# Feed-forward stage: the chosen path's mask comes through DRAM by broadcasting loads, and VectorE applies it one chunk later

## The chip, the cores and the metric

The kernel runs on one core of one Trainium2 chip. Its time is device microseconds from launch to end; of a kernel several runs are made, and the median counts. One execution was also profiled, instruction by instruction.

## What is computed

The whole kernel is one transformer layer over x of shape (8, 1024, 256), in float32: causal attention with 16 heads, a layer norm, and then the feed-forward part, which the change touches. Its core is

```python
x_mixed = _mix(x, mix_kernel)                                  # three-tap mix along the sequence
h = jnp.einsum('bsd,pdm->bspm', x_mixed, W1) + b1              # 9 paths, 64 hidden each
stacked_paths = jnp.einsum('bspm,pmd->bspd', h, W2) + b2
scores = jnp.tanh(x_mixed @ Wo1 + bo1) @ Wo2 + bo2
idx = jnp.argmax(scores, axis=-1)
weights = jax.nn.one_hot(idx, P, dtype=stacked_paths.dtype)
collapsed = jnp.einsum('bspd,bsp->bsd', stacked_paths, weights)
return _layernorm(x + collapsed, gamma, beta)                  # and one more x + ..., layer norm outside
```

Each token keeps one path of nine. The kernel does not pick rows: it multiplies the hidden values of all nine paths by a mask of zeros and ones, and sums all paths in one accumulated product with W2.

## The kernel before

The program has three stages that follow one another: projection, attention, and the feed-forward stage (`feed_stage`, from line 1096), which occupies about the last 375 us of the span. Some leftovers of attention (scaling and storing the last batches' attention outputs) still run in the first turns of the feed-forward stage, on POOL (`add_tiles`, lines 708 and 712).

**Turns.** The feed-forward stage walks through 8 batches of 2 chunks of 512 tokens: 16 turns, numbered n = 0 to 15 here; c = 0 is an even turn and c = 1 an odd one. Every engine has its own hand-written program for a turn, in order, and they are tied by semaphores. The start of a turn is here the first matmul of its hidden layer on PE.

**PE in a turn.** It makes the hidden layer of chunk n in five blocks of 128 rows (`hidden(i)`, line 1576, 4 recorded passes each, 20 in all; the first block holds path 8 in its lower half and the input of the scores in its upper half). After two blocks come the nine scores (line 1589). In odd turns two groups of 8 transposes of the next batch's x (line 1545) lie between the later blocks. Then come the outputs of the chunk **before**, n-1, in four tiles of 128 tokens (`output`, line 1555, 10 passes each), with the transposed choice of chunk n (line 1603) behind the first of them. Five matmuls of chunk n's choice with a fixed 0/1 matrix `widen` (line 1613) spread the choice over 128 rows each in PSUM: these are the mask products. They lie between the output tiles, and they share three PSUM banks, so the fourth and fifth wait until VectorE has used up an earlier one.

**ACT in a turn.** It copies the hidden blocks with their bias out of PSUM into `hid` (lines 1361 to 1368), in odd turns also the transposed x and the first tap of the mix for the next batch; then it copies the choice (lines 1383 and 1386), writes the results of chunk n-2 (`end`, line 1350), and in even turns normalizes half of the next batch (line 1328), the other half in the odd turn.

**VectorE (DVE) in a turn.** First comes the second half of adding x1 to the outputs of chunk n-2 (line 1462, at the end of the turn before in its program), then `finish` of n-2 (statistics and a scaled difference, lines 1410 to 1474), then `choose` of n (six small operations, 1437 to 1449, of which the last one releases the transposes on PE), `finish_rest` of n-2 (1482, 1410 to 1418). In even turns the statistics of the next batch follow (line 1410 on `f_aw`), in odd turns the other two taps of the mix (four operations over 1024 columns, lines 1427 and 1430; PE's next turn waits for the last of them). Then the first `add_x1` of chunk n-1, the five mask multiplications of chunk n (`keep_hidden`, line 1457: mask in PSUM times `hid` into `hm`), and the second `add_x1`.

**POOL** takes the reciprocal roots (line 1263) and adds beta to a chunk (`add_beta`, line 1274, one operation of some 2.4 us per turn). **SP** loads the next batch and stores the results.

After the last turn PE makes the four output tiles of chunk 15, and VectorE, POOL and ACT finish it.

## Time and profile before

| what | us |
|---|---|
| median of 3 runs | 1441.96 (1439.29 to 1444.13) |
| the profiled execution's own time | 1445.97 |
| span of that execution | 1444.3 |
| PE busy | 1378.4 (95% of the span) |
| DVE busy | 1090.4 (75%) |
| ACT busy | 971.8 (67%) |
| POOL busy | 428.2 (30%) |
| feed-forward stage: first hidden matmul of turn 0, of turn 2, of turn 14 | at 1072.08, 1112.27, 1377.13 |
| end of the span after the start of chunk 15's outputs | 1444.3 - 1418.2 = 26.1 |

Times inside the span are counted from its start. A row of the timeline gives a start, a duration, the engine, the line of the kernel, the output and inputs, and in square brackets for how long the engine was idle before it and which instruction ended that. Matmuls overlap in their records, so the distance from one start to the next, not the duration, is what a pass costs.

### The profile page before, as it was taken

What the parts mean: (1) busy time and instruction counts of PE and PEld (TensorE: products, weight loads), DVE (VectorE), ACT (ScalarE), POOL (GpSimd) and SP (SyncE); (2) the same over time, 40 slices, a digit from 0 to 9 for tenths busy, and PEclk for the clock granted to TensorE, in tenths of its full rate; (3) what the DMA queues carried; (4) which work ended last, traced back from release to release, by engine and by line L of the source; (5) the groups of instructions that cost most, each with busy time, mean ns of one, the idle gap of its engine ahead of it and who ended that gap; (6) DMA issues with size and microseconds to landing.
All of it is one profiled execution on the core that took longest, in us unless ns stands there. A gap on an engine that the chain in (4) does not pass through costs nothing. (4 is left out here: it accounts for less than half of the span.)

```text
span 1444.3 us, 25144 instructions
## 1 busy us (share of the span) xinstructions
PE 1378.4 (95%) x8234; PEld 671.0 (46%) x8282; DVE 1090.4 (75%) x2647; ACT 971.8 (67%) x2121; POOL 428.2 (30%) x561
## 2 busy tenths in 40 slices
PE   7999889999999999999999999999889999999994
PEld 4665443343434343343344343333235666656653
DVE  4224667888888888888888888888335888878875
ACT  4665437887888888878778788888755554545632
POOL 3443222111133133133133133142232542212312
PEclk9999999999999999999999999999999999999997
DMA  8898754322753943843844943944525421110001
GB/s 228 262 296 287 227 179 153 110 87 69 187 98 89 198 95 100 188 95 111 185 97 119 173 104 107 180 111 111 84 73 98 80 74 59 59 44 29 16 29 44
DMA packets 166752, 178.20 MB, mean 123 GB/s; under 512 B 26397, under 2 KB 135784, under 8 KB 166632
## 3 DMA queue, kind: packets, MB, share of 16 engines
q1 hardware_dynamic: 158184, 168.31, 46.0%
q10 hardware_dynamic: 8448, 8.39, 1.8%
q8 instruction: 63, 1.03, 0.3%
q14 instruction: 57, 0.47, 0.1%
HBM read 109.79 MB, written 66.06 MB: 122 GB/s over the span
## 5 line engine op out<-in xcount | busy, mean ns | idle before, releaser
L979 ACT ACTIVATE a_probs<-a_ps_s 128x512 f32<-128x512 f32 (+3 forms) x1536 | 661.1, 495 | 162.5 <-PE a_ps_s L1084 133.8
L176 DVE CUSTOM_DVE_ANT_0 h_space<-a_ps_m,a_causal 128x768 f32<-128x768 f32 (+4 forms) x624 | 524.1, 887 | 82.3 <-PE a_ps_m L150 78.2
L1084 PE MATMUL a_ps_s<-s_qs,s_ks 99*128 99x512 bf16 (+3 forms) x1536 | 408.7, 328 | 7.6 <-ACT a_probs L979 4.2
L150 PE MATMUL a_ps_m<-s_ks,s_qs 96*128 96x512 bf16 (+3 forms) x1440 | 343.1, 325 | 5.0 <-DVE a_mx L176 2.9
L929 POOL TENSOR_SCALAR_AFFINE_SELECT a_probs<-a_probs 128x512 f32<-128x512 f32 x256 | 163.9, 640 | 606.9 <-ACT a_probs L979 605.5
L1041 PE MATMUL a_ps_o<-a_probs,s_vq 128*32 128x512 f32 (+3 forms) x3072 | 302.7, 496 | 1.3 <-ACT a_o_sb L958 1.2
L1084 PEld LDWEIGHTS a_ps_s<-s_qs,s_ks 99*128 99x128 bf16 x1536 | 137.3, 96 | 343.4 <-ACT a_probs L979 242.0
L150 PEld LDWEIGHTS a_ps_m<-s_ks,s_qs 96*128 96x128 bf16 x1440 | 131.1, 98 | 61.6 <-DVE a_mx L176 6.6
L1555 PE MATMUL f_ps_o<-f_w,f_hm 128*128 128x256 f32 (+1 forms) x640 | 151.5, 385 | 0.9 <-DVE f_y L1462 0.9
L1555 PEld LDWEIGHTS f_ps_o<-f_w,f_hm 128*128 128x128 f32 (+1 forms) x640 | 121.4, 192 | 27.6 <-issue 8.4
L1041 PEld LDWEIGHTS a_ps_o<-a_probs,s_vq 128*32 128x32 f32 x3072 | 72.6, 109 | 109.5 <-issue 93.7
L545 PE MATMUL p_ps_qk<-p_x_t,p_wqk 128*128 128x512 f32 x256 | 120.0, 598 | 0.1
L359 POOL TENSOR_TENSOR h_space<-p_rest,h_space 128x512 bf16<-128x512 f32 x64 | 73.6, 1156 | 141.8 <-ACT h_space L440 141.7
L397 DVE TENSOR_TENSOR p_rest<-p_ps_qk,h_space 128x512 f32<-128x512 f32 x64 | 44.1, 690 | 87.8 <-ACT h_space L436 78.5
L1263 POOL TENSOR_TENSOR f_rs_b<-f_ve_b,f_half 128x4 f32<-128x4 f32 x32 | 35.0, 1094 | 227.4 <-DVE f_ve_b L1418 227.3
L176 DVE CUSTOM_DVE_ANT_0 a_aw_sb<-a_ps_m,a_causal 128x768 f32<-128x768 f32 (+4 forms) x96 | 80.6, 887 | 17.4 <-PE a_ps_m L150 16.8
L436 ACT ACTIVATE h_space<-p_ps_qk 128x512 bf16<-128x512 f32 x64 | 38.2, 597 | 62.6 <-PE p_ps_qk L545 62.5
L1361 ACT ACTIVATE f_hid<-f_ps_h,f_bias 128x512 f32<-128x512 f32 x64 | 44.0, 687 | 52.5 <-PE f_ps_h L1576 51.6
L1576 PE MATMUL f_ps_h<-h_space,f_w 128*128 128x512 f32 x160 | 76.8, 625 | 0.0
L1366 ACT ACTIVATE f_hid<-f_ps_h,f_bias 64x512 f32<-64x512 f32 x16 | 10.9, 682 | 94.3 <-PE f_ps_h L1576 94.3
L1576 PE MATMUL f_ps_h<-f_xm,f_w 128*128 128x512 f32 x160 | 72.3, 595 | 0.0
L545 PEld LDWEIGHTS p_ps_qk<-p_x_t,p_wqk 128*128 128x128 f32 x256 | 47.4, 192 | 40.2 <-issue 34.8
(138 smaller groups left out, 1315.5 us busy)
## 6 DMA issues: line engine op xcount, KB each, us to landing
qk_parts<-h_space SPq DMA_DIRECT2D x64, 384.0 KB, 4.0
s_qs<-qk_parts SPq DMA_DIRECT2D x192, 128.0 KB, 2.8
s_ks<-qk_parts SPq DMA_DIRECT2D x192, 128.0 KB, 2.8
s_vq<-v_rows SPq DMA_DIRECT2D x32, 448.0 KB, 4.8
f_x_in<-in_L_attn_x_dram ACTq DMA_DIRECT2D x16, 512.0 KB, 6.7
heads_out<-a_o_sb SPq DMA_DIRECT2D x128, 64.0 KB
f_x_in<-in_L_attn_x_dram SPq DMA_DIRECT2D x8, 1024.0 KB, 8.8
f_a_in<-heads_out SPq DMA_DIRECT2D x64, 128.0 KB, 9.1
```

The lines of the kernel that those rows point to most:

```text
L150: last = pe.matmul(out, self.qs[0:TROWS, j, h, q], self.ks[0:TROWS, j, h, s:s + wide], start=k == 0, stop=mask is None)
L176: taken = dve.tensor_tensor_reduce(out=shown[:, i % 2, k * CHUNK:k * CHUNK + width], in0=row, in1=self.causal[:, SEQ - width:SEQ], scale=1 ...
L359: pool.tensor_tensor(parts[:, c, m, 2, :], rest[:, m, :], parts[:, c, m, 1, :], ALU.subtract).then_inc(lo_done, 1)
L397: dve.tensor_tensor(rest[:, m, :], ps_qk[:, m, :], parts[:, c, m, 0, :], ALU.subtract).then_inc(rest_done, 1)
L545: last = pe.matmul(ps_qk[:, m, :], wqk[:, k, m, :], x_t[:, c, k, :], start=(k == 0), stop=(k == KC - 1))
L929: pool.affine_select(out=tile, in_=tile, compare_op=ALU.is_ge, fill=0.0, base=0, pattern=[[0, QUAD], [1, P]], channel_multiplier=-1)\
L979: act.activation(probs[:, st % PB, h, 0:width], ps_s[:, n % BANKS, 0:width], ACT.Exp, scale=SCALE).then_inc(exps[h % 2], 1)
L1041: last = pe.matmul(ps_o[h * OW:(h + 1) * OW, off:CHUNK], vblocks(vq)[:, j, kt, VBLOCK[h] * HD:(VBLOCK[h] + 2) * HD], probs[:, st % PB, h, ...
L1084: pe.matmul(ps_s[:, n % BANKS, 0:width], ks[0:MROWS, j, h, kt * P:(kt + 1) * P], qs[0:MROWS, j, h, q0:q0 + width], start=True, stop=True)\
L1361: act.activation(hid[:, m, :], ps_h[:, (m + 1) % 2, :], ACT.Identity, bias=bias[:, m:m + 1]).then_inc(h_kept, 1)
L1555: ins = pe.matmul(ps_o[:, t // 2, t % 2, :], hm[0:rows, c, m, t * P:(t + 1) * P], w2_sb[0:rows, m, :], start=(m == 0), stop=(m == LAST))
L1576: ins = pe.matmul(ps_h[:, i % 2, :], w1_sb[:, k, 2 * m:2 * m + 2, :].rearrange("d p m -> d (p m)"), xm[e][:, k, c * CHUNK:(c + 1) * CHUNK] ...
```

## The change

The five mask products on PE and their matrix `widen` go, and so do their PSUM banks. In their place:

- ACT copies the transposed choice (9 rows of 512) to `pick_t`, stores it to a DRAM tensor `pick_rows`, waits until the store has landed, and issues two loads that read each row 64 times over into `pmask` (128 partitions, 5 blocks of 512, bf16). The loads wait for the multiplications of the chunk before, which read the same `pmask`.
- ACT writes the hidden layer straight into `hm` and the input of the scores into a tile of its own, `opt`. The hidden layer on PE has three PSUM banks in place of two.
- VectorE multiplies `hm` by `pmask` in place, both operands now in SBUF. It does this for chunk n-1 in turn n, behind `choose(n)` and ahead of `finish_rest(n-2)`; in the last turn's wake, for chunk 15, behind `finish(14)`.
- PE waits for all five multiplications of chunk n-1 before the first output tile of that chunk, still in turn n.

```diff
@@ PE: blocks of the hidden layer @@
-                            if i >= 2:
-                                pe.wait_ge(h_kept, (MC + 1) * n + i)
-                            if i < 2 and before:
-                                pe.wait_ge(hm_done, MC * (n - 1) + (1, 4)[i])
+                            if i >= HB:
+                                pe.wait_ge(h_kept, (MC + 1) * n + i - HB + 2)
+                            elif before:
+                                pe.wait_ge(h_kept, (MC + 1) * n - (1, 0, 2)[i])
@@ PE: outputs and choice @@
                             pe.wait_ge(pick_kept, 2 * n)
+                            pe.wait_ge(hm_done, MC * n)
                             output(n - 1, 1 - c, 0)
                         ...
-                            output(n - 1, 1 - c, 1)
-                        pe.wait_ge(pick_kept, 2 * n + 1)
-                        pe.wait_ge(h_kept, (MC + 1) * (n + 1))
-                        for i in range(MC):
-                            if i >= 3:
-                                pe.wait_ge(hm_done, MC * n + i - 1)
-                            pe.matmul(mask_banks[i], widen[...], pick_t[:, :], ...).then_inc(k_made, 1)
-                            if i in (2, 4) and before:
-                                output(n - 1, 1 - c, 1 + i // 2)
+                            for t in range(1, CT):
+                                output(n - 1, 1 - c, t)
@@ ACT @@
+                def load_masks(n):
+                    act.wait_ge(pick_stored, 16 * (n + 1))
+                    if not (isinstance(n, int) and n == 0):
+                        act.wait_ge(hm_done, MC * n)
+                    act.sem_inc(act_turn, 1)
+                    for d in range(2):
+                        paths = pick_rows[d:PATHS:2, :].rearrange("m (o s) -> o m s", o=1)
+                        act.dma_start(pmask[d * DM:(d + 1) * DM, 0:MC - d, :],
+                                      paths.broadcast_to((DM, MC - d, CHUNK))).then_inc(mask_loaded, 16)
...
-                        act.activation(pick_t[0:PATHS, :], ps_pick[0:PATHS, :], ACT.Copy).then_inc(pick_kept, 1)
+                        act.activation(pick_t[:, :], ps_pick[0:PATHS, :], ACT.Copy).then_inc(pick_kept, 1)
+                        act.wait_ge(pick_kept, 2 * n + 1)
+                        act.dma_start(pick_rows, pick_t[:, :]).then_inc(pick_stored, 16)
                         act.activation(hm[DM:X2, c, LAST, :], ps_pick[0:PATHS, :], ACT.Copy).then_inc(pick_kept, 1)
+                        load_masks(n)
@@ VectorE @@
-                    dve.wait_ge(k_made, MC * n + i + 1)
+                    dve.wait_ge(mask_loaded, MASK_DMAS * (n + 1))
                     dve.wait_ge(h_kept, (MC + 1) * (n + 1))
-                    dve.tensor_tensor(hm[0:rows, c, i, :], mask_banks[i][0:rows, :], hid[0:rows, i, :], ALU.mult)
+                    dve.tensor_tensor(hm[0:rows, c, i, :], hm[0:rows, c, i, :], pmask[0:rows, i, :], ALU.mult)
...
                         choose(n, at)
+                        if c or not first:
+                            for i in range(MC):
+                                keep_hidden(n - 1, 1 - c, i)
...
-                        for i in range(MC):
-                            keep_hidden(n, c, i)
```

**PE, last turn and what follows it.** `f_ps_h` and `f_ps_c` are the hidden layer and scores or choice in PSUM, `f_ps_o` the output tiles, five matmuls each. Before:

```order
L1576 MATMUL f_ps_h<-f_xm,f_w 128x512 x6
L1555 MATMUL f_ps_o<-f_w,f_hm 128x256 x5
L1603 MATMUL f_ps_c<-f_ident,f_pick 9x128 x4
L1555 MATMUL f_ps_o<-f_w,f_hm 128x256 x5
L1613 MATMUL f_ps_h<-f_pick_t,f_widen 128x512 x2
L1613 MATMUL f_ps_k<-f_pick_t,f_widen 128x512
L1555 MATMUL f_ps_o<-f_w,f_hm 128x256 x5
L1613 MATMUL f_ps_h<-f_pick_t,f_widen 128x512
L1613 MATMUL f_ps_k<-f_pick_t,f_widen 128x512
L1555 MATMUL f_ps_o<-f_w,f_hm 128x256 x25
```

And PE in the same place now:

```order
L1607 MATMUL f_ps_c<-f_wo,f_opt 128x9 x4
L1594 MATMUL f_ps_h<-f_xm,f_w 128x512 x6
L1573 MATMUL f_ps_o<-f_w,f_hm 128x256 x5
L1622 MATMUL f_ps_c<-f_ident,f_pick 9x128 x4
L1573 MATMUL f_ps_o<-f_w,f_hm 128x256 x35
```

The output tiles of chunk 14 stand in one run, and the 20 matmuls of chunk 15 directly behind their last 15 (35 in the row).

**VectorE in an odd turn,** from the last operation of `choose` to the second `add_x1` (`f_y`). Before:

```order
L1449 TENSOR_TENSOR f_pick<-f_sc,f_best 128x36
L1482 SCALAR_TENSOR_TENSOR f_z<-f_z,f_rs_b,f_xb 128x256 x4
L1410 BN_STATS f_st_b<-f_z 128x6 x4
L1414 BN_AGGR f_mv_b<-f_st_b 128x2 x4
L1417 TENSOR_SCALAR f_nm_b<-f_mv_b 128x4
L1418 TENSOR_SCALAR f_ve_b<-f_mv_b 128x4
L1427 SCALAR_TENSOR_TENSOR h_space<-h_space,f_mixk 128x1024
L1430 SCALAR_TENSOR_TENSOR f_xm<-h_space,f_mixk 128x1024
L1427 SCALAR_TENSOR_TENSOR h_space<-h_space,f_mixk 128x1024
L1430 SCALAR_TENSOR_TENSOR f_xm<-h_space,f_mixk 128x1024
L1462 TENSOR_TENSOR f_y<-f_ps_o,h_space 128x512
L1457 TENSOR_TENSOR f_hm<-f_ps_h,f_hid 128x512 x2
```

And VectorE in the same turn now:

```order
L1464 TENSOR_TENSOR f_pick<-f_sc,f_best 128x36
L1472 TENSOR_TENSOR f_hm<-f_hm,f_pmask 128x512 x4
L1472 TENSOR_TENSOR f_hm<-f_hm,f_pmask 64x512
L1497 SCALAR_TENSOR_TENSOR f_z<-f_z,f_rs_b,f_xb 128x256 x4
L1425 BN_STATS f_st_b<-f_z 128x6 x4
L1429 BN_AGGR f_mv_b<-f_st_b 128x2 x4
L1432 TENSOR_SCALAR f_nm_b<-f_mv_b 128x4
L1433 TENSOR_SCALAR f_ve_b<-f_mv_b 128x4
L1442 SCALAR_TENSOR_TENSOR h_space<-h_space,f_mixk 128x1024
L1445 SCALAR_TENSOR_TENSOR f_xm<-h_space,f_mixk 128x1024
L1442 SCALAR_TENSOR_TENSOR h_space<-h_space,f_mixk 128x1024
L1445 SCALAR_TENSOR_TENSOR f_xm<-h_space,f_mixk 128x1024
```

The five multiplications went from behind the mix to ahead of `finish_rest` and the mix.

## Rows read from the trace of the kernel before

**Rows 1.** The page, busy time of each engine over the span
```profile
PE 1378.4 (95%) x8234; PEld 671.0 (46%) x8282; DVE 1090.4 (75%) x2647; ACT 971.8 (67%) x2121; POOL 428.2 (30%) x561
```

**Rows 2.** Stretches: length, busy PE, PEld, DVE, ACT, POOL; clock, DMA share, GB/s
```profile
1112.27:1377.13 264.86, 253.41 (x1009) 165.20 (x1020) 218.75 (x614) 135.96 (x228) 83.58 (x76) 0.99 0.18 52
1220.78:1244.40 23.62, 22.00 (x93) 14.46 (x93) 19.54 (x44) 13.22 (x22) 4.74 (x4) 1.00 0.21 67
1244.40:1264.41 20.01, 19.95 (x77) 12.88 (x77) 16.43 (x58) 9.44 (x16) 6.58 (x6) 1.00 0.08 26
```

**Rows 3.** Timeline of PE in turns 7 and 8 (starts at 1220.78 and 1244.40)
```profile
1234.83 2.43 PE L1555 MATMUL f_ps_o<-f_w,f_hm 128*128 128x256 f32 x10
...
1241.42 0.39 PE L1613 MATMUL f_ps_h<-f_pick_t,f_widen 128*128 128x512 bf16 x1 [1.35 <-DVE f_hm L1457]
...
1242.24 2.33 PE L1555 MATMUL f_ps_o<-f_w,f_hm 128*128 128x256 f32 x10
1244.40 3.60 PE L1576 MATMUL f_ps_h<-h_space,f_w 128*128 128x512 f32 x8
...
1256.74 2.43 PE L1555 MATMUL f_ps_o<-f_w,f_hm 128*128 128x256 f32 x10
```

**Rows 4.** Timeline of DVE in turn 7: choose, finish_rest, mix, add_x1, multiplications
```profile
1225.60 0.20 DVE L1437 TENSOR_TENSOR f_sc<-f_ps_c,f_bo 128x36 f32<-128x36 f32 x1
...
1226.91 1.67 DVE L1482 SCALAR_TENSOR_TENSOR f_z<-f_z,f_rs_b,f_xb 128x256 f32<-128x256 f32 x4
...
1232.59 3.13 DVE L1427 SCALAR_TENSOR_TENSOR h_space<-h_space,f_mixk 128x1024 f32<-128x1024 f32 x1 [1.66 <-ACT h_space L1341]
...
1239.48 0.68 DVE L1462 TENSOR_TENSOR f_y<-f_ps_o,f_x 128x512 f32<-128x512 f32 x1
1240.08 1.28 DVE L1457 TENSOR_TENSOR f_hm<-f_ps_h,f_hid 128x512 f32<-128x512 f32 x2
```

**Rows 5.** Timeline of DVE and POOL in turn 5, where the mix meets add_beta
```profile
1188.84 1.28 DVE L1427 SCALAR_TENSOR_TENSOR h_space<-h_space,f_mixk 128x1024 f32<-128x1024 f32 x1 [1.19 <-ACT h_space L1341]
1188.96 3.37 POOL L1274 TENSOR_TENSOR f_xb<-h_space,f_gb 128x1024 f32<-128x1024 f32 x1
1190.16 3.25 DVE L1430 SCALAR_TENSOR_TENSOR f_xm<-h_space,f_mixk 128x1024 f32<-128x1024 f32 x1
```

**Rows 6.** By line: a DVE product with both operands in SBUF, ns min/median/max
```profile
L671 DVE TENSOR_TENSOR a_inv<-a_inv,a_wsum x8: 292/293/293, 385.6 to 1114.1; 128x128 f32<-128x128 f32 x8
```

**Rows 7.** DMA issues from 1000 us on (median us to landing)
```profile
out_dram<-f_res SPq DMA_DIRECT2D x16, 512.0 KB, 2.9
f_aw<-aw_rows SPq DMA_DIRECT2D x7, 1024.0 KB, 6.0
...
s_qs<-a_mrow SPq DMA_DIRECT2D x3, 8.0 KB, 1.9
```

**Rows 8.** Tile f_x_in: what one DMA issue takes on ACT's queue, ns min/median/max
```profile
L282 ACTq DMA_DIRECT2D f_x_in<-in_L_attn_x_dram x16: 374/385/764, 0.8 to 162.1; - x16
```

**Rows 9.** Timeline of ACT in turn 6 (start at 1200.77): choice copied, next x normalized
```profile
1213.22 0.59 ACT L1383 ACTIVATE f_pick_t<-f_ps_c 9x512 bf16<-9x512 bf16 x1 [1.79 <-PE f_ps_c L1603]
...
1216.84 2.08 ACT L1328 ACTIVATE h_space<-f_aw,f_nb_a,f_rs_a 128x256 f32<-128x256 f32 x4 [0.32 <-POOL f_nb_a L1269]
```

**Rows 10.** Timeline of PE at the end of turn 0
```profile
1085.06 0.39 PE L1603 MATMUL f_ps_c<-f_ident,f_pick 128*9 128x128 bf16 x4
...
1089.15 4.94 PE L1576 MATMUL f_ps_h<-h_space,f_w 128*128 128x512 f32 x8
```

**Rows 11.** Timeline of DVE in turn 3, the mix beside POOL's add_tiles
```profile
1147.18 1.64 DVE L1430 SCALAR_TENSOR_TENSOR h_space<-h_space,f_mixk 128x1024 f32<-128x1024 f32 x1
```

**Rows 12.** Timeline after the last turn: PE's last outputs, DVE's last finish
```profile
1418.19 8.89 PE L1555 MATMUL f_ps_o<-f_w,f_hm 128*128 128x256 f32 x40 [0.88 <-DVE f_y L1462]
...
1429.62 1.41 DVE L1410 BATCH_NORM_STATS2 f_st_b<-f_y 128x6 f32<-128x256 f32 x4 [1.82 <-ACT f_res L1350]
```

**Rows 13.** A stretch at the stage's start, behind a change of stage; columns as in Rows 2
```profile
1072.00:1078.00 6.00, 6.00 (x8) 2.58 (x9) 0.00 (x0) 1.78 (x4) 1.41 (x12) 0.50 0.64 203
```

More of the change, by code:

```diff
@@ L1114, in feed_stage @@
         X2 = DM + PATHS
+        HB = 3
+        MASK_DMAS = 16 * 2
         ones = sb("f_ones", [P, P], F32)
@@ L1360, in keep_hidden @@
                             act.wait_ge(h_made, MC * n + m + 2)
-                            act.activation(hid[:, m, :], ps_h[:, (m + 1) % 2, :], ACT.Identity,
+                            act.activation(hm[:, c, m, :], ps_h[:, (m + 1) % HB, :], ACT.Identity,
                                            bias=bias[:, m:m + 1]).then_inc(h_kept, 1)
-                        act.wait_ge(hm_done, MC * n)
+                        if not (isinstance(n, int) and n == 0):
+                            act.wait_ge(sc_made, n)
+                        if not (isinstance(n, int) and n < 2):
+                            act.wait_ge(o_made, 2 * (n - 1))
                         act.wait_ge(h_made, MC * n + 1)
-                        act.activation(hid[DM:P, LAST, :], ps_h[DM:P, 0, :], ACT.Tanh,
+                        act.activation(opt[DM:P, :], ps_h[DM:P, 0, :], ACT.Tanh,
                                        bias=bias[DM:P, LAST:MC]).then_inc(h_kept, 1)
-                        act.activation(hid[0:DM, LAST, :], ps_h[0:DM, 0, :], ACT.Identity,
+                        act.activation(hm[0:DM, c, LAST, :], ps_h[0:DM, 0, :], ACT.Identity,
                                        bias=bias[0:DM, LAST:MC]).then_inc(h_kept, 1)
@@ L1382, in turn @@
                         act.wait_ge(pick_made, n + 1)
-                        act.activation(pick_t[0:PATHS, :], ps_pick[0:PATHS, :], ACT.Copy).then_inc(pick_kept, 1)
-                        if not (isinstance(n, int) and n < 2):
-                            act.wait_ge(o_made, 2 * (n - 1))
+                        if not (isinstance(n, int) and n == 0):
+                            act.wait_ge(pick_stored, 16 * n)
+                        act.activation(pick_t[:, :], ps_pick[0:PATHS, :], ACT.Copy).then_inc(pick_kept, 1)
+                        act.wait_ge(pick_kept, 2 * n + 1)
+                        if not (isinstance(n, int) and n == 0):
+                            act.wait_ge(mask_loaded, MASK_DMAS * n)
+                        act.sem_inc(act_turn, 1)
+                        act.dma_start(pick_rows, pick_t[:, :]).then_inc(pick_stored, 16)
                         act.activation(hm[DM:X2, c, LAST, :], ps_pick[0:PATHS, :], ACT.Copy).then_inc(pick_kept, 1)
+                        load_masks(n)
                         if not (isinstance(b, int) and b == 0):
@@ L1454, in keep_hidden @@
                     rows = P if i < LAST else DM
[L1455 removed]
+                    dve.wait_ge(mask_loaded, MASK_DMAS * (n + 1))
                     dve.wait_ge(h_kept, (MC + 1) * (n + 1))
[L1457 removed]
+                    dve.tensor_tensor(hm[0:rows, c, i, :], hm[0:rows, c, i, :], pmask[0:rows, i, :], ALU.mult)\
                        .then_inc(hm_done, 1)
@@ L1523, in _ @@
                 finish(n, TAIL, at)
+                for i in range(MC):
+                    keep_hidden(n + 1, 1, i)
                 finish_rest(n, TAIL, at)
```

30 lines of the change are left out of this document (11 added, 19 removed).

## The prediction

> **What bounds the kernel now.** I read the page's busy line first: PE is busy 95% of the span, DVE 75%, ACT 67% [rows 1]. A share over the whole span says little about the last stage, so I cut that stage at the starts of its turns. An even turn is 20.01 us with PE busy 19.95 of it; an odd turn is 23.62 us with PE busy 22.00 and DVE 19.54 [rows 2]. So PE sets the pace of even turns, and in odd turns PE waits too. The timeline of PE shows where: the fourth mask product waits 1.35 us for VectorE's multiplications, and the outputs that could run stand behind it [rows 3]. VectorE comes late because the multiplications stand behind the mix, which ends only at 1239.48 [rows 4]. The engine to watch is therefore PE, with DVE close behind in odd turns.
>
> **What PE saves.** I rebuild a turn without the mask products. One output tile costs 1244.40 - 1242.24 = 2.16 us from start to start. In the even turn the second tile starts at 1256.74, that is 12.34 after the turn's start; three tiles more end at 12.34 + 6.48 = 18.82, against 20.01: 1.19 us less. In the odd turn it starts at 1234.83, 14.05 after the start; 14.05 + 6.48 = 20.53 against 23.62: 3.09 less, of which about 1.2 are products and 1.9 the waits between them [rows 2, 3].
>
> - Turns 2 to 13 took 264.86 us [rows 2]; at PE's new pace they take 6 x (18.82 + 20.53) = 236.1. Gain 28.8. (Some of the odd turns were longer than 23.62; that is in the 264.86.)
> - Turn 14 is like the other even ones: 1.2. Turn 15 began at 1377.13 + 20.01 = 1397.14 and chunk 15's outputs at 1418.19 [rows 2, 12], 21.05 later, with a wait of 0.88 in it; as an odd turn without transposes it takes 18.82: 2.2.
> - Turn 0 has no outputs, so its products stood bare: from the end of the transposes, 1085.06 + 0.32, to 1089.15, 3.7 us [rows 10]. Of this I give some back. ACT now stores the choice and waits for it before it normalizes the next batch, and turn 1's tanh stands behind that: copy ends about 1086.3, store issued 0.4 [rows 8], landed 1.9 later [rows 7], two loads issued 0.8, normalizing 2.1 [rows 9], tanh 0.7: 1092.2. PE would ask for it at 1085.6 + 3.6 = 1089.2. Turn 1 so loses 3.0, and itself saves some 2.4 (no products, no half clock in its first matmuls, which took 4.94 where 3.60 is usual [rows 3, 10]). Together about 3.1.
>
> Sum on PE: 28.8 + 1.2 + 2.2 + 3.1 = **35.3 us**.
>
> **What VectorE gives back.** The multiplications are the same number, 5 per turn. From PSUM one operation of 512 columns takes 0.68 and two multiplications in a row 1.28, so the second starts 0.60 behind the first [rows 4]. Both operands in SBUF at this size do not occur. A product of SBUF operands over 128 columns takes 0.293 [rows 6], a sum over 36 columns, one operand in SBUF, 0.20 [rows 4]; the difference is 0.0010 us a column, which gives 0.69 for 512. The nearest row on the other side is the mix, 1.28 for 1024 columns [rows 5]: half of that and a fixed part of 0.1 is 0.75. I take 0.61 from start to start, 3.05 for five, and keep 0.60 and 0.75 as ends.
>
> The table in the Trainium skill, VectorE: DVE Perf Modes, section "The TRN2 errata — SBUF-src ops pay a fixed extra latency per instruction", gives 58 cycles of fixed cost for SBUF sources and 120 for PSUM, so by it a multiplication would be 0.065 us cheaper than now, and the sum 1 to 2 us better. A formula in the same section gives 691 ns for 512 columns and agrees with what the rows gave; no run here shows the operation itself.
>
> Now the order. In a turn VectorE begins `choose` 4.82 after the start and is done at 6.13 [rows 4]; the multiplications end at 9.2.
> - *Even turn:* the first output tile starts 2.6 us ahead of the second, at 9.8, and its weights, which are `hm`, are loaded 0.4 before. VectorE is done at 9.2: no wait, with 0.1 to 0.2 to spare. At 0.75 a piece it would be 0.5 late.
> - *Odd turn:* `finish_rest` took from 1226.91 to the idle time before 1232.59, 4.02; that idle time of 1.66 goes, since the mix now starts later than ACT's part is ready. So the mix starts at 9.2 + 4.0 = 13.2. It took 6.89 [rows 4], and POOL's add_beta falls into it. How the two meet is seen in turn 5 [rows 5]: VectorE's first operation took 1.28 and POOL, started 0.12 behind it, 3.37, so it ran 2.2 beyond the first one's end; VectorE's second took 3.25. Each holds the other off for a whole operation. That stays, so I take four operations of 1.25 and POOL's 2.2, together 7.2, and the mix ends at 20.4. PE needs it for the next turn; with 0.25 to load weights the next turn starts at 20.7, against 20.53. That is 0.2 in each of six odd turns: **1.2 us**.
> - *Turns 3 and 4:* here POOL runs its 16 tiles of add_tiles. A two-operand SBUF operation beside them took 1.64 where 1.28 is usual [rows 5, 11], some 0.4 more. Before, the multiplications read the mask from PSUM and ran beside POOL's tiles at their usual time. Now POOL's tiles, pushed on by the shorter turns, meet four operations of `finish` and five multiplications: 9 x 0.4 = 3.6, less the 0.1 to spare, and 0.5 at the end of turn 3's mix. **4.0 us**, once.
>
> The Trainium skill, SBUF — State Buffer, section "Who interferes with whom", says that a VectorE instruction with two SBUF inputs and a POOL instruction that reads SBUF exclude one another for the whole instruction, which speaks against moving the mask out of PSUM. By that rule, the trace agrees (3.25 and 3.37 above). In the steady turns POOL has only reciprocal roots to do when the multiplications run.
>
> **The masks' way.** In an even turn ACT copies the choice 12.45 after the start, done 13.0 [rows 9]; store issued 13.4, landed 15.3 (8 KB took 1.9 [rows 7]); two loads issued at 16.1. They are needed at the next `choose`'s end, 18.82 + 6.13 = 24.95: **8.9 us** of room for 576 KB. 512 KB land in 2.9 and 1024 KB in 6.0 [rows 7]; I take 4 to 5. So the transfer is hidden, and DMA is busy only 8 to 21% of these turns [rows 2]. On ACT, waiting for the store holds up the results of n-2 (2.1 us, ready at 18.2) and the normalizing. That one started at 16.07 [rows 9], and is moved by the multiplications ahead of its statistics anyway, to 19.1, done at 21.2; the next tanh could start at 18.82 + 1.9 = 20.7, and has 1.0 to spare until PE wants it. Cost nothing; with a store of over 3 us it would start to cost.
>
> **The tail.** This is where the change costs most. After turn 15 nothing is left for PE until chunk 15 is multiplied. VectorE needs from the end of chunk 14's outputs 4.8 for `add_x1` and `finish` (what it needs in every turn), 3.05 for the multiplications, 0.25 until PE runs: PE stands for 8.1 us where it stood for none. Against this, the last finish no longer waits 1.82 for ACT's results [rows 12]. **6.3 us.** Behind a gap at the stage's start PE ran six microseconds at a granted 0.50, the lower of its two levels (1.2 in place of 2.4 GHz) [rows 13]; I expect the same behind 8 us of nothing, half of 6: **3.0 us** (0 to 4.4, half of what the 8.89 us of outputs [rows 12] would be doubled by).
>
> **Sum.** 35.3 - 1.2 - 4.0 - 6.3 - 3.0 = 20.8 us off the span of 1444.3. The profiled execution took 1445.97, 4.0 above the median; I take 20.8 off the median: 1441.96 - 20.8 = **1421**.
>
> **Rivals.**
> - *PE's pace throughout* (15%): no meeting with POOL in turns 3 and 4, no half clock at the end, 0.60 a multiplication. Gain 35.3 - 6.3 = 29, time 1413. For it: POOL may be through its tiles earlier. Against it: rows 11, 13.
> - *VectorE is the bound* (17%): 0.75 a multiplication. Even turns wait 9.9 - 9.4 = 0.5 and some hand-over, say 0.6, odd ones 0.7 more: 7 x 0.6 + 6 x 0.7 = 8.4 more, time 1430. For it: in an odd turn VectorE was busy 19.5 of 23.62 [rows 2], which is 95% of 20.53, so every tenth counts. Against it: what the product over 128 columns takes [rows 6].
> - *ACT is held by its store* (10%): at 4.5 us to landing the loads go out 2.6 later, results and normalizing with them, past their spare: some 1.5 per pair of turns, 7 x 1.5 = 10, time 1432. Against it: 1.9 for 8 KB.
> - *The masks come late* (8%), the one that ends slower: the store takes nine rows, and each load reads the same few kilobytes of DRAM 64 times. It decides from 8.9 us on; each microsecond above costs one in each of 14 turns, since VectorE stands in `keep_hidden` with `finish_rest`, the statistics and the mix queued behind it. At 10.4 us the gain is gone; at 12 us it is 3.1 x 14 = 43 against 21: 1464. Against it: 6.0 for 1024 KB.
>
> **How the numbers follow.** The forecast with its own spread (1416 to 1427: the clock, turns 3 and 4, the first turns) has 50%. The range of 1411 to 1435 takes in the first three rivals and leaves the last out. About 0.3%, 4 us, is what a measurement here can tell. Faster than that: all but the last rival and part of the held or bound cases, 87%; within it 5%; slower 8%.
>
> **What would show it.** In the changed profile: even turns of 18.8 and odd ones of 20.5 to 20.8 between first hidden matmuls; no wait at the first output tile except in turn 4 (up to 3.5); multiplications of 0.69; the loads landing within 5 us and never the last thing VectorE waits for; a gap of 8 us on PE ahead of the last 40 passes, and a granted clock below 1 behind it. I am wrong if VectorE's first multiplication has idle time before it that a DMA ends, if the multiplications take over 0.7, or if even turns are over 19.3.

## The result, and the profile after the change

The changed kernel takes 1437.8 us (median of 17 runs, 1434.24 to 1442.61); the kernel before, on the same chip, 1442.13 (17 runs, 1439.29 to 1446.83). The ratio is 0.9967, with a 95% interval of [0.9955, 0.9978]: faster by 0.33%, a fifth of the forecast. The prediction said 1421 with a range of 1411 to 1435; the measured median lies 2.8 us above the range.

The profiled execution took 1437.07 us with a span of 1435.4. I cut its last stage at the starts of its turns, as was done for the kernel before [rows 2]. Each row is a stretch from turn 2 on, then what came behind turn 15; columns as in [rows 2].

```profile
1106.33:1125.90 19.57, 19.23 (x73) 12.30 (x72) 17.24 (x60) 5.17 (x8) 4.02 (x4) 1.00 0.81 131
1125.90:1153.68 27.78, 24.01 (x90) 16.03 (x88) 20.64 (x44) 17.15 (x30) 14.07 (x11) 0.88 0.26 71
1153.68:1175.49 21.81, 19.19 (x73) 12.31 (x72) 19.36 (x58) 6.43 (x11) 12.60 (x16) 1.00 0.41 132
1175.49:1196.25 20.76, 20.70 (x89) 14.05 (x88) 19.51 (x44) 15.90 (x28) 9.55 (x7) 1.00 0.26 72
1196.25:1215.18 18.93, 18.93 (x73) 12.39 (x72) 16.39 (x59) 7.36 (x12) 4.18 (x5) 1.00 0.38 114
1215.18:1235.81 20.63, 20.63 (x89) 13.86 (x88) 19.33 (x44) 15.30 (x26) 9.35 (x6) 1.00 0.23 56
1235.81:1262.83 27.02, 22.00 (x73) 14.14 (x73) 16.72 (x59) 8.40 (x15) 6.58 (x6) 0.87 0.30 82
1262.83:1283.47 20.64, 20.64 (x89) 14.05 (x88) 19.39 (x44) 14.15 (x24) 6.94 (x4) 1.00 0.19 55
...
1381.55:1408.43 26.88, 19.09 (x73) 12.20 (x72) 20.05 (x60) 7.36 (x12) 5.93 (x5) 0.91 0.21 62
1408.43:1435.40 26.97, 11.45 (x40) 9.33 (x40) 12.17 (x43) 4.15 (x8) 5.95 (x6) 0.69 0.11 39
```

Read the first number behind the stretch. Turns 6 and 7 are what the change was forecast to give: 18.93 and 20.63 us, where [rows 2] has 20.01 and 23.62, with TensorE busy in all of it. Turns 9 to 14 (left out but for the first) repeat them within 0.1 us. Two turns stand out. **Turn 3** took 27.78 and **turn 8** 27.02 us, 7 and 8 more than their like. In both, the granted clock is below 1 (0.88, 0.87) and TensorE's busy time is 3 us above that of its like, so that each of the two is a wait and, behind it, a time at the lower clock.

The timeline of TensorE in turn 8 (start in us, duration, group, and in brackets the idle time ahead and what ended it):

```profile
1240.42 5.42 PE L1594 MATMUL f_ps_h<-h_space,f_w 128*128 128x512 f32 x12
1250.86 4.63 PE L1573 MATMUL f_ps_o<-f_w,f_hm 128*128 128x256 f32 x10 [5.02 <-DVE f_hm L1472]
```

TensorE stood 5.02 us for VectorE's multiplications, and its next ten products took 4.63 us where [rows 3] has 2.43. The timeline of VectorE says why the multiplications were late:

```profile
1235.59 1.28 DVE L1477 TENSOR_TENSOR f_y<-f_ps_o,f_x 128x512 f32<-128x512 f32 x2
1240.35 1.41 DVE L1425 BATCH_NORM_STATS2 f_st_b<-f_y 128x6 f32<-128x256 f32 x4 [3.49 <-issue]
1244.02 0.38 DVE L1429 BATCH_NORM_AGGREGATE f_mv_b<-f_st_b 128x2 f32<-128x6 f32 x4 [2.26 <-issue]
...
1247.63 3.09 DVE L1472 TENSOR_TENSOR f_hm<-f_hm,f_pmask 128x512 f32<-128x512 f32 x5
```

The two waits have no releaser ("issue"): no semaphore, no DMA of the program ended them. They are the only such waits of more than 0.2 us that VectorE has in the stage. And they stand at one special place: turns 4 to 7 and 8 to 11 are the two passes of a hardware loop on each engine, and the first wait follows VectorE's jump back. In the table of DMA queues over 1237 to 1248 us there is a kind that the program never asked for:

```profile
q14 instruction: 3, 0.02, 0.7%
```

Three packets in a queue of kind "instruction". On the whole page that queue moved 62 packets and 0.51 MB, 8 KB apiece. The trace does not name the engine that a packet is for, and the queue need not serve VectorE alone; what ties these three to VectorE is when they come. In the trace these three start at 1238.8, 1242.7 and 1245.6 us, the first two 1.5 and 1.3 us ahead of VectorE's resumptions. The kernel before had no such packet and no such wait there.

Turn 3 has another story. This is ScalarE's timeline at the end of turn 2 and in turn 3:

```profile
1120.13 0.27 ACTq L1399 DMA_DIRECT2D pick_rows<-f_pick_t  x1
1120.45 0.58 ACT L1400 ACTIVATE f_hm<-f_ps_c 9x512 f32<-9x512 bf16 x1 [0.45 <-ACT f_pick_t L1394]
1127.17 1.25 ACTq L1357 DMA_DIRECT2D f_pmask<-pick_rows  x2
1128.47 2.07 ACT L1345 ACTIVATE f_res<-f_z,f_nb_b,f_rs_b 128x256 f32<-128x256 f32 x4 [7.43 <-issue]
1130.45 2.06 ACT L1323 ACTIVATE h_space<-f_aw,f_nb_a,f_rs_a 128x256 f32<-128x256 f32 x4
1132.53 0.68 ACT L1375 ACTIVATE f_opt<-f_ps_h,f_bias 64x512 f32<-64x512 f32 x1
```

The store of the 9 KB of choices is issued at 1120.13, and the two loads that wait for it only at 1127.17, 7.0 us later. In turn 6 it is 1.4 us. ScalarE stands meanwhile, with the results, the normalizing and turn 3's tanh behind it, and TensorE then waits 3.77 us for that tanh. The chain of waits has this as two of its longest pieces:

```profile
1100.56 7.28 DMA pick_rows<-f_pick_t
1120.13 6.92 DMA pick_rows<-f_pick_t
```

DMA was full at the time. Over these two stretches (columns as above, the DMA share is next to last) the time of its packets was 0.90 and 1.07 of what sixteen engines have.

```profile
1100.56:1107.90 7.34, 7.34 (x32) 5.81 (x31) 4.00 (x5) 0.59 (x1) 0.00 (x0) 1.00 0.90 94
1120.13:1127.10 6.97, 6.97 (x31) 5.62 (x30) 5.11 (x24) 0.58 (x1) 3.98 (x5) 1.00 1.07 191
```

Last, the operation that the prediction had to price without a row, from the view of the tile f_pmask (ns, minimum, median and maximum), and TensorE's last outputs:

```profile
L1472 DVE TENSOR_TENSOR f_hm<-f_hm,f_pmask x80: 674/684/693, 1090.7 to 1407.7; 128x512 f32<-128x512 f32 x64, 64x512 f32<-64x512 f32 x16
...
DMA to landing us min/median/max: 4.3/4.8/5.3
```
```profile
1408.43 11.45 PE L1573 MATMUL f_ps_o<-f_w,f_hm 128*128 128x256 f32 x40 [7.79 <-DVE f_hm L1472]
```

### The profile page after: what moved, and what is told of

The parts are those of the page before. It is cut to its first block and busy times, and to the rows that moved or that the text cites. A ratio compares the mean times of both kernels' runs of the same rounds, so it can differ in the third digit from the quotient of the medians.

```text
span 1435.4 us, 25035 instructions
## 1 busy us (share of the span) xinstructions
PE 1363.4 (95%) x8170; PEld 666.4 (46%) x8202; DVE 1092.6 (76%) x2647; ACT 970.7 (68%) x2121; POOL 437.2 (30%) x558
## 5 line engine op out<-in xcount | busy, mean ns | idle before, releaser
L1258 POOL TENSOR_TENSOR f_rs_b<-f_ve_b,f_half 128x4 f32<-128x4 f32 x32 | 39.7, 1240 | 212.0 <-DVE f_ve_b L1433 212.0
L1367 ACT ACTIVATE f_hm<-f_ps_h,f_bias 128x512 f32<-128x512 f32 x64 | 43.9, 686 | 52.6 <-PE f_ps_h L1594 52.0
L1345 ACT ACTIVATE f_res<-f_z,f_nb_b,f_rs_b 128x256 f32<-128x256 f32 x64 | 33.2, 589 | 62.3 <-issue 34.0
## 6 DMA issues: line engine op xcount, KB each, us to landing
s_qs<-qk_parts SPq DMA_DIRECT2D x192, 128.0 KB, 2.8
s_ks<-qk_parts SPq DMA_DIRECT2D x192, 128.0 KB, 2.8
f_a_in<-heads_out SPq DMA_DIRECT2D x64, 128.0 KB, 9.3
```

The source lines that it names most:

```text
L1367: act.activation(hm[:, c, m, :], ps_h[:, (m + 1) % HB, :], ACT.Identity, bias=bias[:, m:m + 1]).then_inc(h_kept, 1)
```

## The experiments

The theories before the first of them: (1) turn 8 is VectorE's own code, which it has to fetch again at the jump back; (2) turn 3 is ScalarE standing behind a store that SyncE's transfers hold up; (3) the 7.79 us ahead of the last outputs hold 3.09 us that need not be there. The rival to all three: these stretches share a cause (the transfers and TensorE's clock), or a time won in one is lost in the next.

### VectorE's loop written out

```diff
-            with eng.Fori(1, BATCH // 2 - 1) as pair:
-                for e in range(2):
-                    turn(2 * pair + e, e, False)
+            if eng in unrolled:
+                for b in range(2, BATCH - 2):
+                    turn(b, b % 2, False)
+            else:
+                with eng.Fori(1, BATCH // 2 - 1) as pair:
+                    for e in range(2):
+                        turn(2 * pair + e, e, False)
...
+                unrolled.append(dve)
```

> The changed kernel with one edit: VectorE's turns 4 to 11, a hardware loop over four turns run twice, are written out, so VectorE never branches back. The other engines keep their loops. Theory A (in turn 8 VectorE stands 3.49 and 2.26 us for its own code, since the jump back lands on instructions that it no longer holds; the trace shows 8 KB instruction transfers at 1238.8 and 1242.7 us): the two waits go, turn 8 falls from 27.02 to the 18.93 us of the other even turns, and the time falls by about 8 us, from 1437.8 to about 1430. Rival B (the stretch is held by what else moves there, the residual load and the output store between 1236 and 1241 us, or by TensorE's own jump back): turn 8 stays at 26 to 27 us and the time within 1 us of 1437.8. Rival C (straight code has to be fetched too and stalls elsewhere): turn 8 falls and other turns grow, time between 1433 and 1438.

Measured: 1428.66 us (1427.87 to 1431.33), ratio to before 0.991 [0.9888, 0.9931]. That is 9.1 us below the changed kernel by the medians and 8.2 by the ratios (0.9967 - 0.991 of 1442). Turn 8 of this kernel, columns as above:

```profile
1236.19:1255.12 18.93, 18.93 (x74) 12.42 (x73) 16.22 (x59) 7.36 (x12) 4.41 (x6) 1.00 0.39 115
```

18.93 us, like every other even turn; the two waits are gone. DMA moved about as much in it as before (0.39 of 18.93 us against 0.30 of 27.02), so what else moved there was not the cause. Turn 3 is still long (26.2 us). Theory A holds, B and C fall.

The control is the same edit in the kernel before:

> The kernel before with the same edit alone: VectorE's four-turn loop written out. Its trace has no VectorE wait at the jump back (turn 8 took 25.5 us there, turns 6 and 12 took 23.6) so that theory A expects almost nothing, 0 to 2 us faster, the 2 us if turn 8's extra is the same thing in small. A theory by which written-out VectorE code is by itself faster (cheaper waits on constants) expects the same 8 us here as in the changed kernel.

(The turn of 25.5 us in the kernel before is turn 9, not turn 8, which took 20.01 [rows 2].)

Measured: 1440.09 us (1436.91 to 1443.84), ratio 0.999 [0.9974, 1.0005]: nothing that can be told from no change, and far from the 8 us that written-out code would have to bring by itself.

### Where the loop stands

If VectorE fetches its code in pieces of 8 KB, then what has to be fetched again may hang on where the loop lies among the pieces. So the loop is kept, and N idle instructions are put ahead of VectorE's first turn (N is 64, 10, 138 and 32):

```diff
+                for _ in range(64):
+                    dve.sem_inc(carrier, 1)
                 turns(dve, turn, after_first, lambda: None)
```

> The changed kernel with 64 idle instructions (increments of a semaphore that nobody waits for) on VectorE ahead of its first turn, while it waits 12.7 us for the first scores anyway. Nothing else moves; the loop is kept, but stands 64 instructions later in VectorE's program. Theory A1 (the waits in turn 8 depend on where the loop's first and last instruction fall among the 8 KB pieces, of 128 instructions, in which the code arrives): the two waits of turn 8 change; if they go, the time is 1429 to 1430, and the three instruction transfers between 1238 and 1246 us are missing. Theory A2 (any jump back costs it, wherever the loop stands, because the changed loop is too long or its code always gone): turn 8 stays at 26 to 27 us, 1437 to 1438.

> The changed kernel with 10 idle instructions on VectorE ahead of its first turn, so that the loop begins at the same place (instruction 2122 of VectorE's program) as in the kernel before. Theory A1 by the loop's start: turn 8 falls to 18.9 us and the time to about 1430. By the loop's end (16 instructions earlier than in the kernel before) or by its length: turn 8 stays at 26 to 27 us and the time at 1437.

> The kernel before with the same 64 idle instructions on VectorE. Its loop is longer than the changed one (344 instructions against 328), and its jump back cost nothing. Theory A1 (place decides): either nothing changes, or turn 8 grows by 5 us or more with instruction transfers beside it, which would show that the kernel before was merely lucky with its place. Theory A2 (the changed loop itself is at fault): nothing changes.

> The changed kernel with 138 idle instructions on VectorE ahead of its first turn: 10 that made turn 8's waits go, and 128, one 8 KB piece. Only turn 8 is to be read (by 0.115 us apiece, from the kernel with 64, the idle instructions delay the first turns by some 10 us). If the place within an 8 KB piece decides: turn 8 takes 18.9 us without a VectorE wait. If it is the place within 16 KB or the whole distance: turn 8 takes 26 to 27 us.

> The changed kernel with 32 idle instructions. With 0 the waits are there (3.5 and 2.3 us), with 10 they are gone, with 64 they are back (6.2 us). If the good places are a stretch of some length within a piece, 32 lies in it or just behind it: turn 8 takes 18.9 us (good) or 26 to 27 us. Either answer only bounds the good stretch: 10 to 32 and more, or under 22 instructions long above 10.

Measured, each kernel's turn 8 (columns as above). With 64 idle instructions the wait stays:

```profile
1237.60:1264.55 26.95, 21.40 (x74) 13.69 (x73) 16.45 (x59) 8.10 (x14) 6.12 (x6) 0.87 0.28 82
```
```profile
1244.68 1.41 DVE L1425 BATCH_NORM_STATS2 f_st_b<-f_y 128x6 f32<-128x256 f32 x4 [6.20 <-issue]
```

With 10 it is gone, and with 138 (10 and another 128) and with 32 too; the timeline of VectorE at the jump back with 10 has only the usual 0.18 us:

```profile
1236.39:1255.41 19.02, 19.02 (x73) 12.49 (x73) 16.62 (x59) 7.36 (x12) 4.05 (x5) 1.00 0.38 114
```
```profile
1237.62 1.41 DVE L1425 BATCH_NORM_STATS2 f_st_b<-f_y 128x6 f32<-128x256 f32 x4 [0.18 <-DVE f_y L1477]
```
```profile
1243.05:1262.08 19.03, 19.03 (x74) 12.49 (x74) 16.61 (x59) 7.36 (x12) 4.06 (x5) 1.00 0.38 114
```
```profile
1238.44:1257.37 18.93, 18.93 (x74) 12.38 (x73) 16.46 (x59) 7.36 (x12) 4.12 (x5) 1.00 0.40 115
```

And the kernel before, which never had the wait, gets it with 64 idle instructions: two instruction packets between 1241 and 1244 us, and on VectorE

```profile
1243.32 1.41 DVE L1410 BATCH_NORM_STATS2 f_st_b<-f_y 128x6 f32<-128x256 f32 x4 [2.70 <-issue]
```

Its turn 8 took 21.39 us for 20.01 in [rows 2]; most of the wait fell into time that VectorE had to spare. Its one run took 1441.16 us.

| kernel | loop of VectorE: first instruction, number of instructions | first instruction, mod 128 | VectorE's waits in turn 8 | turn 8 | time |
|---|---|---|---|---|---|
| changed | 2112, 328 | 64 | 3.49 and 2.26 | 27.02 | 1437.8 |
| changed, 10 idle | 2121, 328 | 73 | none | 19.02 | 1428.74 (1 run) |
| changed, 32 idle | 2143, 328 | 95 | none | 18.93 | 1431.36 (1 run) |
| changed, 64 idle | 2175, 328 | 127 | 6.20 | 26.95 | 1438.73 |
| changed, 138 idle | 2249, 328 | 73 | none | 19.03 | 1436.27 (1 run; its first turns start late) |
| before | 2122, 344 | 74 | none | 20.01 | 1442.13 |
| before, 64 idle | 2185, 344 | 9 | 2.70 | 21.39 | 1441.16 (1 run) |

The places are counted in the program as built; what stands ahead of it on the chip is not in the trace. One idle instruction fewer than written stands in each. Four of the kernels have one run only; what they show is read from their traces.

What follows. The length of the loop is not the cause, since the longer one of the kernel before has no wait. The place is: ten instructions that do nothing take the waits away, and 9 us of the one run's time. They changed nothing else there: its turns 5 to 7 and 9 to 14 are within 0.2 us of the changed kernel's. The change shortened VectorE's program ahead of the loop by ten instructions and the loop by sixteen. Putting ten back is enough to take the waits away; what the masks do has no part in it.

The instruction packets say the same without the waits. This is the second pass (turns 8 to 11) of the changed kernel, 1237 to 1315 us:

```profile
q14 instruction: 5, 0.04, 0.2%
```

With 64 idle instructions there are five as well, and in the kernel before with 64 there are four. In the kernel before and in those with 10, 32 and 138 idle instructions that queue moves nothing in the whole pass. That is what one would see if in a good place all of the loop's code were still there for the second pass, and in a bad one not. Over the whole span the kernels with the wait move 62 or 63 packets, those without it 57 to 59.

That the places repeat every 128 instructions is not shown. One place was tried 128 further on, and it was good like the first; three of the five places tried in the changed kernel are good.

### The mask loads behind ScalarE's other work

```diff
-                        load_masks(n)
+                        if last:
+                            load_masks(n)
                         if not (isinstance(b, int) and b == 0):
                             end(n - 2, c)
                         if c == 0 and not last:
                             normalize(b + 1, 1 - e, 0)
+                        if not last:
+                            load_masks(n)
```

> The changed kernel with one edit: on ScalarE the two mask loads with their wait for the store's landing stand behind the result's and the normalizing activations of the turn instead of ahead of them (the last batch keeps the old order). Theory A (turn 3 lost 6.6 us because ScalarE stood 7 us for a store that landed late beside SyncE's transfers of the batches' last sums): turn 3 falls from 27.78 to 21 or 22 us, the wait of the score products for the tanh (3.77 us) goes, the time falls by 5 to 7 us to 1431 to 1433. Rival B (the masks now come too late for VectorE): hm waits for the masks in turns 2 and 3, turn 3 stays over 25 us, time 1436 or more. In the other turns both expect 0.3 us at most either way.

Measured: 1433.8 us (1431.87 to 1437.22), ratio 0.9944 [0.9924, 0.9963], 4.0 us below the changed kernel by the medians and 3.3 by the ratios, less than expected. Turns 3 and 4:

```profile
1127.49:1148.12 20.63, 20.63 (x89) 14.04 (x88) 19.48 (x44) 14.64 (x25) 10.18 (x6) 1.00 0.24 61
1148.12:1173.07 24.95, 20.87 (x74) 13.29 (x72) 20.92 (x59) 8.53 (x15) 17.38 (x22) 0.93 0.38 125
```

Turn 3 is down by 7.15 us to the length of every other odd turn. But turn 4 is up from 21.81 to 24.95. VectorE and GpSimd in it:

```profile
1151.59 3.63 DVE L1492 SCALAR_TENSOR_TENSOR f_z<-f_y,f_mv_b,f_gb 128x256 f32<-128x256 f32 x4
1153.14 3.34 POOL L708 TENSOR_TENSOR f_a_in<-f_a_in,a_inv_in 128x256 f32<-128x256 f32 x4
...
1157.83 4.17 DVE L1475 TENSOR_TENSOR f_hm<-f_hm,f_pmask 128x512 f32<-128x512 f32 x5
```

GpSimd's additions for the last batch (L708, L712) lie on VectorE's products and multiplications: 3.63 us where the same four products take 1.67 [rows 4], and 4.17 where the five multiplications take 3.09. The products were as slow in the changed kernel; the multiplications were not, and TensorE's wait behind them was shorter there:

```profile
1156.91 3.64 DVE L1489 SCALAR_TENSOR_TENSOR f_z<-f_y,f_mv_b,f_gb 128x256 f32<-128x256 f32 x4
1166.23 2.42 PE L1573 MATMUL f_ps_o<-f_w,f_hm 128*128 128x256 f32 x10 [2.62 <-DVE f_hm L1472]
```

Here, with turn 3 short, they also meet the multiplications, and TensorE waits longer:

```profile
1162.13 4.10 PE L1576 MATMUL f_ps_o<-f_w,f_hm 128*128 128x256 f32 x10 [4.08 <-DVE f_hm L1475]
```

So 1.46 us more of waiting and 1.68 more in the ten outputs behind it, at a granted clock of 0.93 over the turn. These are the 3.14 us of the 7.15 that were given back one turn later, and the pair costs 45.58 us where it cost 49.59.

Rival B (masks too late) shows in turn 2 only, where VectorE waited 1.19 us for them. That is not free: turn 2 took 21.93 us instead of 19.57, and turn 1 23.82 instead of 25.51. Over turns 1 to 4 this profiled execution won 3.3 us. Its turn 8 was 1.2 longer (28.23), with its waits in place.

### The other side of the same theory: less traffic

Here the order is the changed kernel's, but the sixteen gathering transfers move one head's part. The kernel leaves out the other heads of the last batch, so it is good for its times only.

```diff
-            sp.dma_start(a_in[r * HD:(r + 1) * HD, :, :], heads[r]).then_inc(self.in_loaded, 16)
+            k = 1 if small else HEADS
+            sp.dma_start(a_in[r * HD:(r + 1) * HD, 0:k, :], heads[r][:, 0:k, :]).then_inc(self.in_loaded, 16)
...
-            sp.dma_start(self.inv_in[r * HD:(r + 1) * HD, :, :, :].rearrange("h n t i -> h n (t i)"),
-                         spread[r].broadcast_to((HD, HEADS, P))).then_inc(self.inv_loaded, 16)
+            k = 1 if small else HEADS
+            sp.dma_start(self.inv_in[r * HD:(r + 1) * HD, 0:k, :, :].rearrange("h n t i -> h n (t i)"),
+                         spread[r][:, 0:k].broadcast_to((HD, k, P))).then_inc(self.inv_loaded, 16)
```

> The changed kernel with the 16 transfers that gather the last batch's attention output and its factors (a_in and a_inv_in, 128 KB each, issued by SyncE in turns 1 and 2) cut to one head of eight, so the output of batch 7 is not the reference's; their number, order and waits stay. They are what fills the DMA engines (busy share 9 tenths and more) when the chosen paths' store of turns 1 and 2 takes 7.4 and 7.0 us to land instead of 1.4. Theory A (that traffic holds the small store, ScalarE stands behind it, and turn 3 is late): both stores land in 1.4 to 3 us, turn 3 falls from 27.78 to about 21 us, and the time by about 6 us, to 1430 to 1433; turn 8 keeps its 26 to 27 us. Turn 4 keeps its 22 us if it comes from GpSimd's additions, which are untouched. Rival B (the store is slow there for another cause, such as the residual's 1 MB transfers or ScalarE's own queue): turn 3 stays over 25 us.

(There are sixteen heads, not eight as this says; the cut is to a sixteenth.) Measured: 1433.41 us (1431.67 to 1434.13), ratio 0.9945 [0.9929, 0.996]. ScalarE at the end of turn 2:

```profile
1123.22 0.27 ACTq L1401 DMA_DIRECT2D pick_rows<-f_pick_t  x1
...
1124.72 1.26 ACTq L1359 DMA_DIRECT2D f_pmask<-pick_rows  x2
```

1.5 us from store to loads instead of 7.0, in turn 1 1.4 instead of 7.4; turn 3 took 20.63 us and turn 4 24.84. Theory A holds: that traffic holds the store, and the store holds ScalarE. That turn 4 would keep its 22 us was wrong, for the reason seen above: its length depends on when turn 3 ends. Both ways to free ScalarE gain about the same, 4.0 and 4.4 us by the medians, 3.3 and 3.2 by the ratios. Turn 8 keeps its waits in this kernel (25.81 us).

### The last chunk's multiplications first

```diff
-                finish(n, TAIL, at)
                 for i in range(MC):
                     keep_hidden(n + 1, 1, i)
+                finish(n, TAIL, at)
```

> The changed kernel with one edit: for the last chunk VectorE's five multiplications stand ahead of the statistics and products of chunk 14, not behind them. Theory A (TensorE's wait of 7.79 us ahead of chunk 15's outputs is 3.9 us of that work, 3.09 of multiplications and the way there): the wait falls to about 4 us and the time by 3 to 4 us, or by up to 6 if TensorE's clock then doesn't fall in the tail (12 products took 2.08 and 10.44 us for 42). Rival B (the masks of chunk 15, issued at 1396.1 and landed about 5 us later, come last): the wait falls by under 2 us. Rival C (chunk 14's results, now 3.1 us later, push VectorE's tail): nothing gained, 1437 to 1438.

Measured: 1434.32 us (1432.58 to 1439.03), ratio 0.9946 [0.9928, 0.9964], 3.5 us below the changed kernel by the medians, 3.0 by the ratios. TensorE's last outputs:

```profile
1406.18 10.60 PE L1573 MATMUL f_ps_o<-f_w,f_hm 128*128 128x256 f32 x40 [4.09 <-DVE f_hm L1472]
```

The wait fell from 7.79 to 4.09 us, and the outputs behind it took 10.60 us instead of 11.45. Theory A holds; the clock gives back 0.9 of the 2.6 us that it cost.

### All three together

> The changed kernel with the three edits together: VectorE's loop written out, the mask loads behind ScalarE's other work of the turn, the last chunk's multiplications ahead of chunk 14's statistics. Alone they brought 9.1, 4.0 and 3.5 us by the medians. Theory (three separate causes that do not share their time): the sum, 16.6 us, so about 1421 us, with every turn from 5 to 14 at 18.9 or 20.6 us, turn 3 at 20.6, turn 4 at 22 to 25 and TensorE's wait ahead of the last outputs at 4.1 us. Rival (they share time, since a stretch won early is given back at TensorE's half clock or in turn 4, where VectorE shares its time with GpSimd's additions): 1425 or more.

Measured: 1421.43 us (1419.93 to 1432.71), ratio 0.9864 [0.9832, 0.9896]. The sum of the three single gains is 9.1 + 4.0 + 3.5 = 16.6, and 1437.8 - 16.6 = 1421.2: they don't share their time. By the ratios it is 8.2 + 3.3 + 3.0 = 14.5 against 14.9. In the trace turn 3 takes 20.63 us, turn 4 24.70, and the wait ahead of the last outputs is 4.24; turn 2 takes 22.79, as much as the late mask loads cost there.

> The three remedies with VectorE's loop kept: 10 idle instructions ahead of VectorE's first turn in place of the written-out loop, the mask loads behind ScalarE's other work, the last multiplications ahead of chunk 14's statistics. If the place of the loop is the whole cause in turn 8, this equals the kernel with the loop written out: 1420 to 1423 us. If writing the loop out brought something of its own (waits on constants), it is 1 to 3 us slower than that.

Measured: 1422.4 us (1420.15 to 1428.93), ratio 0.9881 [0.9859, 0.9903]. Its interval overlaps the other's; by the times alone the 1 to 3 us of the rival are not excluded (1.0 by the medians, 2.5 by the ratios). The traces decide it: turns 5 to 14 differ by 0.2 us in all. So the loop can stay where ten idle instructions put it into a good place. Either kernel beats both the kernel before, by 1.2 to 1.4%, and the changed one.

## Why the prediction was wrong

It put the steady pace right and missed two turns that are not steady. In its own steps:

- **What PE saves, and what VectorE gives back in a turn: held.** Forecast 18.82 and 20.7 us; measured 18.93 in turns 6, 10, 12 and 14, 20.63 to 20.76 in turns 5, 7, 9, 11 and 13. The one value without a row, a multiplication from SBUF, was taken as 0.69 us long and 0.61 from start to start; it is 0.684, and five take 3.09. By the table in the Trainium skill, VectorE: DVE Perf Modes, section "The TRN2 errata — SBUF-src ops pay a fixed extra latency per instruction", it should have been cheaper than from PSUM by 0.065 us; it takes the same, 0.68 in [rows 4]; here the measurement decides. The rival by which VectorE is the bound fell with this.
- **The masks' way, loads: held.** They land in 4.3 to 5.3 us; forecast 4 to 5. VectorE never waited for them, and the rival that ends slower fell.
- **The masks' way, store and ScalarE: this step failed.** The prediction took 1.9 us to landing from a store of 8 KB and wrote "Cost nothing; with a store of over 3 us it would start to cost". From store to loads it was even better in thirteen turns (1.4) and 3.1 in turn 4, but in turns 1 and 2 it was 7.4 and 7.0 us. That is the rival "ACT is held by its store", whose mechanism is what happened; only it was priced for all turns at 4.5 us, not for two at 7. It cost 4.0 to 4.1 us net (turns 3 and 4 take 49.59 us, 45.58 and 45.47 in the two kernels that free ScalarE). The sign was there: SyncE's transfers of the last batch stand in the code of turns 1 and 2, and in the kernel before 128 KB of theirs took 9.0 us to land, while the 1024 KB of [rows 7] took 6.0 (the row `f_a_in<-heads_out SPq DMA_DIRECT2D x16, 128.0 KB, 9.0` of its DMA issues). The prediction priced the store without them. The Trainium skill, DMA: Bandwidth & Descriptors, section "Issuing engines are not separate DMA queues", says that transfers started by ScalarE and by SyncE run on the same sixteen engines and mix, and the trace agrees (7.0 us beside SyncE's, 1.5 without).
- **Turns 3 and 4: mechanism right, size too small.** The forecast was 21.2 + 22.3 = 43.5 us for the two; with the store's part taken out they take 45.5. So the meeting of VectorE and GpSimd costs 6.0 us when turn 3 is short, the excess of turn 4 (24.95) over 18.93, and not 4.0: a wait of 4.08 and the rest at the lower clock. One row of 1.64 for 1.28 [rows 11] gave 0.4 an operation; beside GpSimd's tiles four products took 3.63 for 1.67, 0.5 each, the five multiplications 4.17 for 3.09, and TensorE's first outputs ran at the lower clock behind the wait (4.10 us for ten, where 2.4 is usual), which the term had not counted.
- **No term for VectorE's code: the largest miss.** Turn 8 took 27.02 us for 18.93: 5.02 us of waiting and 3.07 more of busy time at the lower clock, 8.1 together; without the wait the kernel is 8 to 9 us faster. The prediction put this at nothing. No row of the kernel before showed it, since the loop stood well there.
- **The tail: held.** Forecast 8.1 us of wait and 3.0 of clock; measured 7.79, and 11.45 for the outputs that took 8.89 [rows 12], 2.6.
- **Turn 2 and the first turns.** Turn 2 took 19.57 for 18.82, 0.7 more; turns 0 and 1 (from 1070.54 to 1106.33) took 35.8 for 37.1, 1.3 less.
- **The base.** The 20.8 us were worked out against an execution of 1445.97 us and then taken off the median. That execution was 3.8 us above the median, and 1.9 of it was one odd turn of 25.51 us where others took 23.62, at a granted 0.93. Turns that long were counted as if the change could save them.

```profile
1264.41:1289.92 25.51, 23.68 (x93) 15.60 (x93) 19.78 (x44) 13.22 (x22) 4.70 (x4) 0.93 0.20 62
```

(Turn 9 of the kernel before.) The account: from turn 0 to the end of the span the stage took 372.2 us and takes 364.9; forecast 351.4, so 13.5 are missing. 8.1 (turn 8) + 4.1 (the store) + 2.0 (turns 3 and 4) + 0.7 (turn 2) - 1.3 (turns 0 and 1) is 13.6. Between the medians 4.3 were won of 20.8, 16.5 missing: the 13.5, and 3.1 more since the profiled pair differs by 8.9 (1.5 of it ahead of the stage) where the medians differ by 4.3.

What stays open: why a good place is good. The Trainium skill, Runtime: NRT & Kernel Launch, section "Instruction fetch mechanics", says that instructions are fetched ahead in sequence, in blocks of 16 KiB (256 instructions), that an engine holds two of them, and that a taken branch to code outside of these stalls for a DMA. The trace agrees in kind, not in size: the packets beside VectorE's waits have 8 KB, and a loop in a good place moves none in its second pass. Which pieces are held at the jump back, and so which first instructions are good beyond the places tried (73, 74 and 95 good, 64, 127 and 9 bad, mod 128), wasn't measured. One reading fits all seven kernels of the table, as an estimate: if 8 KB are 128 instructions, as that page's figure for 16 KiB gives, and a piece begins at a place from 65 to 70, mod 128, then the loops that cost nothing lie in three pieces and the others in four. It has a free number in it and was not tested.

## What to carry to other kernels

A change that adds or takes away instructions moves every later loop on its engine; when one pass of a loop is some microseconds longer than all others, with idle time that ends in "issue" right behind the jump back and instruction packets beside it, shift the loop by a few idle instructions before you judge the change. When an engine is made to wait for a small store, price the store beside the fullest transfers of the program and not by its usual time, and let other work of that engine go ahead of the wait where the loads can be late. And of two turns in which something was freed, read the next one too: 3.1 of 7.2 us went back there.

## What the runs showed of the hardware

- Packets of 8 KB in a queue of kind "instruction" come 1.3 to 1.5 us ahead of the end of VectorE's waits at a loop's jump back. A loop of 328 instructions cost 3.5 + 2.3 or 6.2 us at the jump back from two places, and nothing from three others; a longer one of 344 cost nothing or 2.7. Where it cost nothing, that queue moved nothing in the loop's second pass.
- A 9 KB store that is done 1.4 us after its issue in a quiet time took 7.0 and 7.4 us while the DMA engines were 0.9 and more busy with SyncE's transfers.
- In the changed kernel waits of 5.0 and 3.8 us on TensorE were each followed by 3.1 to 3.4 us of extra busy time, the granted clock being 0.87 and 0.88 over the turn; each cost 1.6 and 1.9 times its length. In other kernels here it was less: a wait of 3.88 in turn 3 made it 5.6 us longer, one of 6.55 in turn 8 made it 9.3 longer, 1.4 times each. Waits of 2.62 and 2.71 us in turn 4 made it 2.9 and 4.6 us longer than 18.93, at a granted 1.00 and 0.93, in two kernels. So the price of a wait is not fixed by its length.
- A VectorE multiplication of 512 columns takes the same with both operands in SBUF (0.684 us, the mask in bf16) as with one in PSUM (0.68).
